# GRU recurrence behind a mixture of experts: order of VectorE's waits, idle matmuls in free steps, and a two-column last product

## The diff under test

Three parts. On VectorE the two waits ahead of `p_cur`, of `blend` and of `h_cur` change places: the one on ScalarE (`act_done`) is now written first, the one on VectorE's own earlier instruction second. On TensorE the last of the 12 products of each gate streams B = 2 columns in place of 20 or 40. And a window without side work in chunks 0 to 14 (step 55 behind C, steps 56, 61, 62 and 63 behind both) runs the idle matmuls that only the last chunk had, one of 256 columns or two of 512; where a window holds a transpose of the output (`TURN`), one fewer.

```diff
-    for t in range(1, CT, STEPS):
-        SIDE[t, 1].append((TURN, 0, 0))
+    TURNS = [(t, 1) for t in range(1, CT, STEPS)]
+    for slot in TURNS:
+        SIDE[slot].append((TURN, 0, 0))
...
+                dve.wait_ge(act_done, s * GATES + R + 1)
                 dve.wait_ge(part_ready, parts + H_HIGH)
-                dve.wait_ge(act_done, s * GATES + R + 1)
                 dve.scalar_tensor_tensor(p_cur[:, :, 0:B], sq(tanh_r), 1.0, sq(h_now), ALU.add, ALU.mult
                                          ).then_inc(part_ready, 1)
...
+                dve.wait_ge(act_done, s * GATES + Z + 1)
                 dve.wait_ge(blended, (s + 1) * BLEND_STEP)
-                dve.wait_ge(act_done, s * GATES + Z + 1)
                 dve.scalar_tensor_tensor(blend_v[:, :, 0], tanh_z, 1.0, half_s[:, :], ALU.add, ALU.mult
                                          ).then_inc(blended, 1)
...
+                dve.wait_ge(act_done, s * GATES + C + 1)
                 dve.wait_ge(blended, (s + 1) * BLEND_STEP + 2)
-                dve.wait_ge(act_done, s * GATES + C + 1)
                 dve.tensor_tensor_scan(h_cur[:, 0, :], cand, blend[:, :], 0.0, ALU.mult, ALU.add
                                        ).then_inc(part_ready, 1)
...
-                width = min(FILL if g == C else H_FILL, RANK - at)
+
+                width = B if last_of_sum else min(FILL if g == C else H_FILL, RANK - at)
...
-                if c == CH - 1:
-                    for _ in range(1 + window):
+
+                real = 0 if c == CH - 1 else sum(what != TURN for what, *_ in SIDE[t, window])
+                turning = (t, window) in TURNS
+                if real == 0 or c == CH - 1:
+                    for _ in range(1 + window - turning):
                         mm(up_ps[0][:, 0:IDLE_FILL[window]], ident16[:, :], keep_warm[:, 0:IDLE_FILL[window]],
                            start=True, stop=True, skip_group_check=True)
```

## The program it belongs to

```python
def moe(x, cond):                       # added to x
    w = top-2 weights of the experts, from means of x over time and from cond
    out = 0
    for e in range(4):
        h = gelu(x @ ew1[e] + eb1[e], approximate=True)
        y = h @ ew2[e] + eb2[e]
        out = out + w[:, e][:, None, None] * mask[e][None, :, None] * y
    return out + gelu(x @ sw1 + sb1, approximate=True) @ sw2 + sb2

def step(h, xs):                        # 1024 steps, each on the h of the one before
    xzt, xrt, xht = xs                  # x @ W_z, x @ W_r, x @ W
    z = sigmoid(xzt + h @ U_z + vz)     # vz, vr, vh: cond @ C_g + b_g
    r = sigmoid(xrt + h @ U_r + vr)
    hh = tanh(xht + r * h @ U + vh)
    h_new = (1.0 - z) * h + z * hh
    return h_new, h_new

x = x + moe(x, cond)
out = x + gru(x)
```

## The kernel as it stood

| what | value |
|---|---|
| time, median of 3 runs | 2193.73 us (2191.86 to 2194.32) |
| time of the profiled execution | 2188.36 us |
| its span | 2186.6 us |
| mean granted TensorE clock | 0.913 |
| TensorE busy, matmuls | 2097.8 us (96%) |
| VectorE busy | 1225.8 us (56%) |
| ScalarE busy | 690.5 us (32%) |
| chain that ended last | PE 91%, DVE 3%, ACT 2%, issue 2% |

### One profiled run, no edit

How to read it: one execution, slowest core, us unless ns; L and a number is a source line. 1 busy time by engine, 2 the same in 40 slices (tenths; PEclk the granted TensorE clock), 3 DMA queues, 4 the chain that set the end, 5 groups by cost and what they waited for, 6 DMA issues and landing times.

```text
span 2186.6 us, 102353 instructions
## 1 busy us (share of the span) xinstructions
PE 2097.8 (96%) x42772; PEld 1805.8 (83%) x42772; DVE 1225.8 (56%) x8413; ACT 690.5 (32%) x3780; POOL 216.9 (10%) x520
## 2 busy tenths in 40 slices
PE   8899999999999999999999999999999999999998
PEld 8788888888888888888888888888888888888655
DVE  4465655556565564655656555565555656556554
ACT  3232323323233232333323233232332323333222
POOL 2210101001010010101101011010100101011000
PEclk9998988979799797998989989798897989979899
DMA  7000000000000000000000000000000000000000
GB/s 276 3 4 4 5 3 4 5 3 5 3 5 4 3 4 4 4 4 4 4 4 5 4 4 4 4 5 3 4 5 3 4 4 4 4 4 4 4 4 4
DMA packets 16908, 23.66 MB, mean 11 GB/s; under 512 B 3584, under 2 KB 15159, under 8 KB 16444
## 3 DMA queue, kind: packets, MB, share of 16 engines
q1 hardware_dynamic: 15280, 17.05, 2.2%
q10 hardware_dynamic: 1164, 0.07, 0.0%
HBM read 15.01 MB, written 2.10 MB: 8 GB/s over the span
## 4 chain that ended last, share of the span: by engine, by line
PE 91%; DVE 3%; ACT 2%; issue 2%; POOL 1%; DVEq 0%; ACTq 0%
PE r_ps L781 20%; PE c_ps L781 18%; PE up_ps L688 17%; PE y_ps L706 16%; PE z_ps L781 13%; ACT rc_tanh_ps L402 2%; PE c_ps L722 1%; PE r_ps L722 1%; DVE h_cur L610 1%; PE z_ps L722 1%; DVE p_cur L594 1%; PE y_ps L717 1%; PE z_tanh_ps L728 1%; POOL uf L340 0%; ACT hidden L396 0%
## 5 line engine op out<-in xcount | busy, mean ns | idle before, releaser
L688 PE MATMUL up_ps<-feat,up_w 128*128 128x128 f32 x2528 | 550.9, 319 | 2.3 <-ACT hidden L396 1.0
L706 PE MATMUL y_ps<-hidden,down_w 128*128 128x128 f32 x2528 | 528.3, 307 | 0.0
L610 DVE TENSOR_TENSOR_SCAN h_cur<-rc_tanh_ps,blend 128x8 f32<-128x8 f32 x1024 | 177.6, 173 | 484.8 <-ACT rc_tanh_ps L402 483.5
L781 PEld LDWEIGHTS r_ps<-h_cur,u_high 128*128 128x128 f16 x4096 | 260.4, 98 | 223.5 <-DVE h_cur L610 223.3
L781 PE MATMUL r_ps<-h_cur,u_high 128*128 128x20 bf16 (+5 forms) x4096 | 355.3, 181 | 47.8 <-DVE h_cur L610 42.4
L688 PEld LDWEIGHTS up_ps<-feat,up_w 128*128 128x128 f32 x2528 | 389.5, 205 | 9.6 <-ACT hidden L396 8.9
L402 ACT ACTIVATE rc_tanh_ps<-r_ps 128x4 f32<-128x4 f32 x1024 | 161.8, 158 | 729.2 <-PE r_ps L781 729.1
L781 PE MATMUL c_ps<-p_cur,u_high 128*128 128x40 bf16 (+10 forms) x4096 | 363.6, 186 | 20.1 <-DVE p_cur L594 14.5
L706 PEld LDWEIGHTS y_ps<-hidden,down_w 128*128 128x128 f32 x2528 | 369.0, 194 | 3.3 <-issue 2.2
L594 DVE SCALAR_TENSOR_TENSOR p_cur<-rc_tanh_ps,h_cur 128x4 f32<-128x4 f32 x1024 | 166.9, 163 | 364.3 <-ACT rc_tanh_ps L402 359.5
L781 PEld LDWEIGHTS c_ps<-p_cur,u_high 128*128 128x128 f16 x4096 | 263.6, 98 | 107.6 <-DVE p_cur L594 39.0
(11 more groups left out here) (138 smaller groups left out, 3063.4 us busy)
## 6 DMA issues: line engine op xcount, KB each, us to landing
up_w<-in_L_cond_ew SPq DMA_DIRECT2D x4, 1024.0 KB, 9.3
down_w<-in_L_cond_ew SPq DMA_DIRECT2D x4, 1024.0 KB, 11.0
x_rows<-in_x SPq DMA_DIRECT2D x8, 256.0 KB, 4.4
out<-out_rows SPq DMA_DIRECT2D x128, 16.0 KB, 1.8
up_w<-in_L_cond_sw SPq DMA_DIRECT2D x1, 1024.0 KB, 12.1
down_w<-in_L_cond_sw SPq DMA_DIRECT2D x1, 1024.0 KB, 13.6
cf<-in_L_cond_C_r SPq DMA_DIRECT2D x1, 256.0 KB, 5.8
cf<-in_L_cond_C_z SPq DMA_DIRECT2D x1, 256.0 KB, 5.9
```

The source lines that it names most:

```text
L610: dve.tensor_tensor_scan(h_cur[:, 0, :], cand, blend[:, :], 0.0, ALU.mult, ALU.add).then_inc(part_ready, 1)
L688: last = mm(up_ps[n % 2][:, 0:COLS], up_w[:, e, k, j * P:(j + 1) * P], feat[:, k, c * COLS:(c + 1) * COLS], start=(k == 0), stop=(k == KC ...
L706: last = mm(y_ps[:, m * COLS:(m + 1) * COLS], down_w[:, e, j, m * P:(m + 1) * P], hidden[:, n % TILES_HELD, :], start=False, stop=(m == KC ...
L781: return mm(gate_ps[g][:, at:at + width], w[:, g, k, m * P:(m + 1) * P], moving, start=False, stop=last_of_sum, skip_group_check=True)
```

## Timing with the edit

Change in run time: -10.3%.

The changed kernel takes 1967.29 us (median of 4 runs, 1963.82 to 1970.14) against 2193.1 us before (4 runs, 2191.86 to 2194.32): ratio 0.897, 95% interval 0.895 to 0.8989. The profiled execution has a span of 1968.1 us.

What follows compares the result with a forecast made beforehand. The recurrence bounds the kernel: 1024 serial steps of 1.97 us, about 2020 us, with some 95 us lost, mostly at low clock. Sum: 2194 - 102 - 21 + 10 - 55 = 2026 us, 8 in 10 between 1985 and 2090.

Steps and rivals of the forecast that it cites:

- the waits: VectorE ahead of p_cur and h_cur: swapping moves the separate instruction to the long-met wait, about 0.05 us twice a step, some 102 us.
- the columns: Last low products of C and R on TensorE: two columns shorten the ends by about 14 and 7 ns, 21 us.
- lack of room on TensorE: Behind R the side product leaves TensorE little room before C: 10 us off the waits and columns gains together.
- the clock: Low-clock stretches behind the free windows: filling the windows with idle matmuls should return some 55 of the 95 us lost.
- strongest counter-case: Late wait keeps the separate instruction, narrower products lower the clock in steps at 1.00: about 2270 us; slower given 0.04.

## Review

### Why the kernel became 226 us faster, and why the forecast of 168 fell short

The forecast was 2026 us (1985 to 2090) against 1967.29 measured, 18 us below the range. It took four terms off 2194 us or put them back: 102 us for the waits, 21 us for the columns, 10 us taken back for lack of room on TensorE, and 55 us for the clock.

Two measures are used below. The plain step is the median distance from one new state `h_cur` to the next, over 1024 steps; the excess is the time above it, summed over all steps (98 us in the kernel before, of which the largest part lies in stretches of low clock).

**Main cause.** The kernel became faster mainly because two waits on VectorE's critical path no longer pass through a separate instruction, and for the rest because idle matmuls keep TensorE's clock up. The swap of VectorE's waits, alone, took 137 us off the time (2189.89 to 2052.59 us); the idle matmuls in windows without side work, alone, took 73 us off (2189.89 to 2116.83 us). Both together, without the narrow products, took 1968.89 us, which is the whole result. The narrow products alone measured 2189.75 against 2189.89 us: nothing.

**The waits: the mechanism was right, the size was not.** The forecast said that of two waits ahead of a VectorE operation the one written second gets an instruction of its own on the sequencer, and that the swap moves this instruction to the wait that is long met. It does: in the changed kernel it runs 0.7 us ahead of the last `p_cur`, where it ran less than 0.1 us ahead of it before. A kernel in which `p_cur` had just one wait, with no order changed, showed the cause by itself: there `p_cur` starts 0.19 us behind the start of its tanh and `h_cur`, still with two waits, 0.26, and the kernel took 2114.66 against 2188.77 us. The step that failed is the price. The chain showed 0.03, 0.02 and 0.04 us between tanh and operation, and the forecast kept the 0.03 and a bit of the 0.04, to reach 0.05 us a wait. Measured are 0.07: what stays is a gap of 0.03 us where it was 0.10. The plain step fell by 0.14 us, 143 us over 1024 steps in place of 102. This term is the step of the forecast that failed by most. Why the separate instruction costs 0.07 us, when its own record is 21 ns long, no run here shows. The swap ahead of `blend` is off the chain, as forecast: `p_cur` and `h_cur` account for twice 0.07.

**The columns: the forecast saw the shorter ends and left out what the zeros were for.** It took 14 ns for C and 7 for R from the widths' durations, 21 us. With the two-column products alone the step did shrink, from 1.97 to 1.95 us, which is the forecast's 21 us. But the excess grew from 98 to 127 us and the mean granted clock fell from 0.913 to 0.887, and the time stayed as it was. With all four low products of each gate at two columns the steps at high clock took 1.95 us again, and even the fastest run took 2315.81 us, at a mean clock of 0.787 (the profiled one 2387.35 us at 0.738). The forecast had this as a part of its strongest counter-case, but put nothing of it into the sum. In the changed kernel the same trade is small: with the narrow products the plain step is 1.82 us in place of 1.83, and the excess 34 us in place of 25. So the net of the narrow products, 11 us in the forecast, measured nothing either way.

Narrowing more than the last product would not shorten the chain either: a matmul of 20 columns already starts about 25 ns behind the one before it. The Trainium skill, TensorE: Matmul & The Clock Gate, section "Wait — 56ns, not 53.3ns?", states that "Start-to-start never drops below ≈25 ns however small N is". The trace agrees: from the start of the first to that of the eighth high product it is 0.19 us for R, with 20 columns, and 0.18 us for C, with 40, some 26 ns from one to the next. Cutting the other three low products gave up columns and shortened nothing: 1.95 us a step either way.

**The room behind R: right, and small.** The forecast took 10 us off because C waits for the side product. In a step with side work of the changed kernel C starts 0.24 us behind the start of `p_cur`, in one without 0.22:

```profile
1102.53 0.16 DVE L595 SCALAR_TENSOR_TENSOR p_cur<-rc_tanh_ps,h_cur 128x4 f32<-128x4 f32 x1 [0.34 <-ACT rc_tanh_ps L403]
...
1102.77 0.18 PE L783 MATMUL c_ps<-p_cur,u_high 128*128 128x40 bf16 x1
```

The step loses less than these 0.02 us: its median is 1.820 us in steps with side work and 1.813 in the last chunk, 7 ns or some 6 us over the 900 steps with side work behind Z (60 in each of 15 chunks). The plain steps, to the nanosecond, say the same: 140 ns from the waits alone and 21 from the columns alone would be 161, and together they gave 153, 8 ns or some 8 us. Of the columns' 21 ns, 13 are left once the waits are swapped.

**The clock: right in kind, too small in size.** The forecast read low-clock stretches behind the free windows and expected 55 of about 95 us back. The idle matmuls alone returned 73 us; the excess fell from 98 to 28 us and the mean clock rose to 0.987, with the step unchanged at 1.97 us. What failed here is the size: the forecast had summed the steps around the end of one chunk only, about 7 us, and put the other chunks at "less". Its 55 us are 3.7 us for each of the 15 chunks; the fall of the excess is 4.7. In chunk 8 of the kernel before (a chunk is 64 steps), behind the windows without side work in steps 55 and 56, steps 57 to 59 took 2.36, 2.69 and 2.52 us (granted clock 0.64 in the window over them); steps 60 and 61 again took 1.97, and behind the free windows of steps 61 to 63 the first five steps of chunk 9 took 2.36 to 3.10. With idle matmuls in these windows steps 55 to 63 of chunk 8 take 1.81 to 1.82 us each in the changed kernel. The Trainium skill, TensorE: Matmul & The Clock Gate, section "What's actually happening", says that the low clock is the default and that activity lifts it; the rise from 0.913 to 0.987 by matmuls whose result nobody reads agrees with it.

**What is left.** The 34 us of excess lie in the first steps of the chunks, in two parts. Step 2 takes 2.20 us, and steps 3 and 4 take 2.01 and 2.02, also in chunk 9, whose granted clock is 1.00, so these some 12 us over 15 chunks are not the clock's. In 11 of the 15 chunks the clock then falls all the same, and a few of the steps from step 4 on take up to 2.69 us (in chunk 8 in a window at 0.80); that is the larger part, some 22 us. In step 2 of chunk 9 TensorE idles 0.23 us until ScalarE's gelu is done, ahead of the first expert products of the step:

```profile
1141.93 0.49 PE L689 MATMUL up_ps<-feat,up_w 128*128 128x128 f32 x2 [0.23 <-ACT hidden L397]
```

No run tried whether that wait is what makes step 2 long and lets the clock fall.

One by one the three parts measured 137, 0 and 73 us, where the forecast had 102, 21 less 10, and 55. The waits and the idle matmuls together give 221 us (2189.89 to 1968.89) where their single gains add up to 210. The 11 us are within the width of the intervals (0.9296 to 0.9391 alone is 21 us). An estimate points at the low clock: the shorter step alone is worth 143 us, and three of the four executions with only the waits swapped had some 10 us more excess than the kernel before (about 108 us), which is excess that the idle matmuls remove. No run was made to show it.

### What to carry to other kernels

Where an operation on the critical path has two waits, look in the trace which of them has an instruction of its own on the sequencer, and let it be the one that is met long before; or drop the one that the other implies. Matmuls and columns that only fill TensorE's time can be worth clock: before cutting columns of zeros, or leaving a window empty, price the cut by the granted clock of the stretch behind it and not only by the instruction. And when a term rests on a low-clock stretch, look for a stretch of the same kernel that already has the remedy: its clock tells how much comes back.

### What the hardware showed that was not expected

- A late wait with its own sequencer instruction costs VectorE 0.07 us more than the same wait on the operation: 0.10 us against 0.03 from the end of ScalarE's record to the start of VectorE's, more than the instruction's own 21 ns.
- Cutting three more of a gate's four low products from 20 or 40 columns to two moved no step at high clock (1.95 us both times), and took the mean clock down, from between 0.885 and 0.901 in ten runs to between 0.736 and 0.787 in four.
